# First patches on TensorE wait for patch weights alone; patch weights first in the load order, mask rows on ScalarE's DMA queue

**Profiler page.** One profiled execution on the slowest core, in us unless ns is written; L12 is line 12 of the kernel. 1 busy time (PEld: TensorE's weight loads), 2 busy tenths in 40 slices (PEclk: granted clock), 3 DMA queues, 4 the chain that ended last, 5 costly groups with the idle time before them and its releaser, 6 DMA issues. The chain is left out here.

```text
span 2474.7 us, 51930 instructions
## 1 busy us (share of the span) xinstructions
PE 1932.8 (78%) x16288; PEld 1609.9 (65%) x16289; DVE 1679.7 (68%) x4511; ACT 1052.6 (43%) x1724; POOL 1151.5 (47%) x2043
## 2 busy tenths in 40 slices
PE   2788988989898888889888898898842999998000
PEld 2667777777677677767767776776522999997000
DVE  2567777767676677767667776777523888886686
ACT  0134444444344344434434443444422766765223
POOL 1011444434444444434434443444462777777576
PEclk9899999999999999999999999999655999999555
DMA  4445555555455555545555454554215444443886
GB/s 142 130 121 144 144 151 157 139 146 154 127 151 145 140 140 149 147 132 136 157 138 143 134 157 129 146 155 118 74 46 189 163 167 156 168 160 130 330 319 262
DMA packets 190563, 379.49 MB, mean 153 GB/s; under 512 B 44256, under 2 KB 138080, under 8 KB 179680
## 3 DMA queue, kind: packets, MB, share of 16 engines
q1 hardware_dynamic: 153440, 319.19, 44.0%
q0 software_dynamic: 36864, 57.15, 7.4%
HBM read 235.36 MB, written 139.82 MB: 152 GB/s over the span
## 5 line engine op out<-in xcount | busy, mean ns | idle before, releaser
L647 PE MATMUL ps_tok<-w_tok,xk 128*98 128x192 f32 x3072 | 594.0, 338 | 77.5 <-DMA k_aug<-key_rows 44.6
L988 DVE TENSOR_REDUCE maxes<-ps_m 114x4 f32<-114x912 f32 x384 | 422.4, 1100 | 311.5 <-PE ps_m L698 307.8
L647 PEld LDWEIGHTS ps_tok<-w_tok,xk 128*98 128x98 f32 x3072 | 485.6, 169 | 123.8 <-issue 81.2
L547 ACT ACTIVATE probs<-ps_e 114x912 f32<-114x912 f32 x384 | 356.2, 928 | 366.7 <-PE ps_e L722 330.5
L471 POOL DMA_INDIRECT xs_d<-x2p,slot x256 | 293.6, 1147 | 72.3 <-issue 72.3
L1293 POOL DMA_INDIRECT o_d<-o_g,dest x256 | 258.2, 1008 | 88.1 <-issue 87.0
L698 PE MATMUL ps_m<-k_aug,q_aug 49*114 49x228 f32 x1536 | 154.1, 279 | 74.6 <-DMA k_aug<-aug_d 74.3
L400 POOL TENSOR_TENSOR var_eps<-mv,eps 114x2 f32<-114x2 f32 x64 | 12.5, 195 | 404.8 <-DVE mv L1029 404.8
L742 PE MATMUL ps_oy<-probs,v 114*32 114x228 f32 x3072 | 199.7, 380 | 1.2 <-DVE o_n L1007 0.6
L722 PE MATMUL ps_e<-q_aug,k_aug 50*114 50x228 f32 x1536 | 185.2, 320 | 17.4 <-issue 15.7
L722 PEld LDWEIGHTS ps_e<-q_aug,k_aug 50*114 50x114 f32 x1536 | 109.1, 179 | 102.0 <-issue 78.5
(11 more groups left out here) (244 smaller groups left out, 4992.1 us busy)
## 6 DMA issues: line engine op xcount, KB each, us to landing
xk<-in_x_k SPq DMA_DIRECT2D x64, 1176.0 KB, 5.2
aug_d<-qk_c SPq DMA_DIRECT2D x256, 171.0 KB, 3.2
xg<-xs_d SPq DMA_DIRECT2D x64, 544.0 KB, 3.7
q_aug<-aug_d SPq DMA_DIRECT2D x128, 171.0 KB, 4.1
k_aug<-aug_d SPq DMA_DIRECT2D x128, 171.0 KB, 4.1
parts<-o_d SPq DMA_DIRECT2D x19, 1152.0 KB, 6.9
q_aug<-aug_d SPq DMA_DIRECT2D x128, 85.5 KB, 3.1
k_aug<-aug_d SPq DMA_DIRECT2D x128, 85.5 KB, 3.9
```

The lines of the kernel that those rows point to most:

```text
L547: nc.scalar.activation(probs[:, t, pp:pp + 2].rearrange("p a e n -> p e a n"), pair_scores(ps_e), ACT.Exp, scale=SCALE).then_inc(s["exp_do ...
L647: mm = pe.matmul(ps_tok[0:PT, t * E:(t + 1) * E], xk[b][:, k, t * PT:(t + 1) * PT], w_tok[:, k, :], start=(k == 0), stop=(k == KC + KH - 1))
L988: nc.vector.tensor_reduce(maxes[im.par][:, t, :, pp:pp + 2], pair_scores(ps_m), AX.X, ALU.max).then_inc(s["max_read"], 1)
```

**Starting point.**

| | us |
|---|---|
| median of 3 runs (lowest to highest) | 2490.52 (2485.54 to 2491.5) |
| the profiled execution: its time | 2476.74 |
| its span in the trace | 2474.7 |
| busy in the span: PE / PEld / DVE / ACT / POOL | 1932.8 / 1609.9 / 1679.7 / 1052.6 / 1151.5 |
| mean granted TensorE clock, share of full speed | 0.909 |
| idle time of TensorE before the patch matmuls, all 64 images | 77.5 |

**Computes.**

```python
h = einsum('bnd,ed->bne', patches, proj_w) + proj_b       # patches of 5 shifted images
h = layer_norm(h) * gamma + beta
h = concatenate([h, txt], axis=1)                         # 196 + 32 tokens of 192
q, k, v = heads(layernorm(h) @ W)                         # 12 heads of 16
attn = einsum('bhnm', q, k) * SCALE
attn[..., 1:, 0] = finfo.min                              # the mask
h = h + softmax(attn) @ v @ Wproj.T
h = h + layer_norm(moe_top2(layernorm(h)) + layernorm(h))
```

**Patch.** The slab of the first shift and three of the other four are loaded first, into three buffers in place of two; the third buffer is a part of `probs_all` that nothing else holds at that time. Then come image 0, the halo weights and the identity; the last slab is issued after the first addition; biases, texts and image 1 follow, then the other weights as before. The 24 DMAs of the mask rows move from SyncE's queue, where they came last, to ScalarE's, where they come first, as soon as their constants are filled. Before its first matmul TensorE waits for the patch weights and the identity alone; its waits for the split weights, the mask rows and GpSimd's constants move to the first instructions that read them.

```diff
@@ -74,6 +74,7 @@
         self.pair = (k % 8) // 2
 
         self.live = not isinstance(self.n, int) or 0 <= self.n < B
+        self.opens = isinstance(self.n, int) and self.n == 0
 
 
 AGES = 10
@@ -145,7 +146,7 @@
         def borrowed(start, shape):
             return probs_all[:, start:start + math.prod(shape)].rearrange("p (a b) -> p a b", a=shape[0])
 
-        w_add = [borrowed(n * KC * E, (KC, E)) for n in range(2)]
+        w_add = [borrowed(n * E, (KC, E)) for n in (0, 6, 22)]
         wqk_f = borrowed(12 * E, (2, 2 * E))
         wv_f = borrowed(16 * E, (2, E))
         wp_f = borrowed(18 * E, (2, E))
@@ -199,7 +200,7 @@
         ps_oy = psum("ps_oy", [P, 512])
         ps_oz = psum("ps_oz", [P, 512])
 
-        names = """w_load center_in rows_in const_ready w_split
+        names = """w_load patch_in center_in rows_in const_ready w_split
             tok_done tok_biased stats1 rstd1 centred h_ready stats2 rstd2 xn_once xn_ready
             xn_turned xh_ready xl_ready qk_done qh_ready ql_ready v_done v_ready
             aug_stored max_scores max_read max_turned max_ready exp_scores exp_done
@@ -208,7 +209,7 @@
             stats3 rstd3 moved x2_once x2_ready x2_turned x2h_ready x2l_ready w1_done u_ready logits_done lg_ready
             route_in route_exp route_chain chosen_ready largest_ready pick_chain counts_done counts_ready slotted beta_added""".split()
         s = {n: sem(n) for n in names}
-        add_in = [sem(f"add_in{b}") for b in range(2)]
+        add_in = [sem(f"add_in{b}") for b in range(3)]
         x_in = [sem(f"x_in{b}") for b in range(2)]
         txt_in = [sem(f"txt_in{b}") for b in range(4)]
         q_in = [sem(f"q_in{b}") for b in range(2)]
@@ -243,18 +244,23 @@
                 sp.dma_start(h[im.oct][PT:TOK, :, :], txt[im.n].rearrange("(t p) e -> p t e", p=TT)
                                ).then_inc(txt_in[im.quad], 16)
 
+            def add(n):
+                sp.dma_start(w_add[n % 3], w_center[n + 1].rearrange("(t p) e -> p t e", p=P)).then_inc(add_in[n % 3], 16)
+
+            sp.dma_start(w_tok[:, 0:KC, :], w_center[0].rearrange("(t p) e -> p t e", p=P)).then_inc(s["center_in"], 16)
+            for n in range(3):
+                add(n)
             load_image(Image(0, 0, B), None)
-            load_image(Image(0, 1, B), None)
-            load_text(Image(0, 0, B))
-            load_text(Image(0, 1, B))
-            w(ident[:, :], ident_d)
-            sp.dma_start(w_tok[:, 0:KC, :], w_center[0].rearrange("(t p) e -> p t e", p=P)).then_inc(s["center_in"], 16)
-            for n in range(2):
-                sp.dma_start(w_add[n], w_center[n + 1].rearrange("(t p) e -> p t e", p=P)).then_inc(add_in[n], 16)
-            w(w_tok[:, KC:KC + KH, :], w_halo.rearrange("(t p) e -> p t e", p=P))
+            sp.dma_start(w_tok[:, KC:KC + KH, :], w_halo.rearrange("(t p) e -> p t e", p=P)).then_inc(s["patch_in"], 16)
+            sp.dma_start(ident[:, :], ident_d).then_inc(s["patch_in"], 16)
+            sp.wait_ge(s["sums"], 1)
+            add(3)
             w(tokb[:, :], tok_b)
             w(tokg[:, :], tok_g)
             w(tokbeta[:, :], tok_beta)
+            load_text(Image(0, 0, B))
+            load_image(Image(0, 1, B), None)
+            load_text(Image(0, 1, B))
 
             for dst, src in ((wqk_f, wqk), (wv_f, wv), (wp_f, wproj)):
                 w(dst[:, 0, :], src[0:P, :])
@@ -271,18 +277,6 @@
             w(tri[:, :], tri_d)
             w(rank[:, :, :], rank_d)
             w(token[:, :, :], token_d)
-
-            for n in range(2):
-                sp.wait_ge(s["sums"], n + 1)
-                sp.dma_start(w_add[n], w_center[n + 3].rearrange("(t p) e -> p t e", p=P)).then_inc(add_in[n], 16)
-
-            sp.wait_ge(s["const_ready"], 4)
-            for b in range(4):
-                for e in range(2):
-                    r = 64 * e + 48
-                    sp.dma_start(q_aug[b][r:r + 1].bitcast(F32), query_row[:]).then_inc(s["rows_in"], 16)
-                    for c in range(2):
-                        sp.dma_start(k_aug[b][r + c:r + c + 1].bitcast(F32), key_rows[:, c]).then_inc(s["rows_in"], 16)
 
             def store_qk(im):
 
@@ -362,7 +356,7 @@
                 sp.wait_ge(x2_out[b], 32 * (B // 4))
                 sp.wait_ge(sent[b], 16 * B)
 
-        W_TOTAL = (1 + 1 + 3 + 9 + 10) * 16
+        W_TOTAL = (3 + 9 + 10) * 16
         ROWS = 24 * 16
 
         @block.gpsimd
@@ -575,6 +569,14 @@
             def exp_router(im):
                 act.wait_ge(s["route_in"], im.half + 1)
                 nc.scalar.activation(r8[1][:], r8[0][:], ACT.Exp).then_inc(s["route_exp"], 1)
+
+            act.wait_ge(s["const_ready"], 4)
+            for b in range(4):
+                for e in range(2):
+                    r = 64 * e + 48
+                    act.dma_start(q_aug[b][r:r + 1].bitcast(F32), query_row[:]).then_inc(s["rows_in"], 16)
+                    for c in range(2):
+                        act.dma_start(k_aug[b][r + c:r + c + 1].bitcast(F32), key_rows[:, c]).then_inc(s["rows_in"], 16)
 
             act.wait_ge(s["w_load"], W_TOTAL)
             high(w1_h[:], w1_f[:], "w_split")
@@ -665,6 +667,8 @@
 
             def queries_keys(im, half):
                 i = im.n
+                if im.opens and half == 0:
+                    pe.wait_ge(s["w_split"], 8)
                 if half == 0:
                     pe.wait_ge(s["xh_ready"], i + 1)
                     pe.wait_ge(s["xl_ready"], i + 1)
@@ -689,6 +693,8 @@
 
                 i, q = im.n, im.quad
                 t, pp = g // 3, 2 * (g % 3)
+                if im.opens and g == 0:
+                    pe.wait_ge(s["rows_in"], ROWS)
                 if g == 0:
                     pe.wait_ge(q_in[im.par], 16 * Q_DMAS * (im.half + 1))
                 at_least(pe, s["max_read"], 6 * i + g)
@@ -801,6 +807,7 @@
 
             def counts(im, newer):
                 m = im.half
+                pe.wait_ge(s["const_chain"], 6 + EXPERTS)
                 pe.wait_ge(s["chosen_ready"], m + 1)
                 at_least(pe, s["counts_ready"], m)
                 if newer.live:
@@ -870,10 +877,8 @@
                 if at[4].live:
                     attend(at[4], 1)
 
+            pe.wait_ge(s["patch_in"], 32)
             pe.wait_ge(s["sums"], 4)
-            pe.wait_ge(s["w_split"], 8)
-            pe.wait_ge(s["const_chain"], 6 + EXPERTS)
-            pe.wait_ge(s["rows_in"], ROWS)
             run_steps(pe, B, step)
 
         @block.vector
@@ -893,8 +898,8 @@
             dve.wait_ge(s["center_in"], 16)
             for n in range(4):
                 at_least(dve, s["sums"], n)
-                dve.wait_ge(add_in[n % 2], 16 * (n // 2 + 1))
-                nc.vector.tensor_tensor(w_tok[:, 0:KC, :], w_tok[:, 0:KC, :], w_add[n % 2], ALU.add
+                dve.wait_ge(add_in[n % 3], 16 * (n // 3 + 1))
+                nc.vector.tensor_tensor(w_tok[:, 0:KC, :], w_tok[:, 0:KC, :], w_add[n % 3], ALU.add
                                         ).then_inc(s["sums"], 1)
 
 
```

**Predicted.** The prediction took the start, where the first matmul waits for the last mask-row DMA, to delay a TensorE-busy pipeline. Of 27 us gained there, 22 to 23 go through: 2490.5 - 22.5 = 2468 us, between 2460 and 2479.

**After the run.** The edit saved 0.89% of the run time.

| | before | after |
|---|---|---|
| time, median of 7 runs each (lowest to highest), us | 2490.52 (2477.92 to 2494.64) | 2463.81 (2458.09 to 2474.58) |
| ratio after / before | | 0.9911, 95% interval 0.9883 to 0.9938 |
| the profiled execution: its time / its span | 2476.74 / 2474.7 | 2463.81 / 2462.0 |
| TensorE's first matmul starts | 44.63 | 20.08 |
| second image's first matmul | 55.59 | 34.65 |

The account below looks back on a forecast made before the run.

Parts of the forecast that it names:

- The mask rows run beside the loads on ScalarE's queue: Kernel start: 24 mask-row issues, about 20 us on SyncE's queue, run on ScalarE's from about 5 to near 23 us.
- The first matmul starts near 17 us: TensorE's first patches wait only for patch weights, 4.8 MB at about 325 GB/s, and the last addition; before 44.63 us.
- The first image ends near 28 us and costs nothing: TensorE's first image: its 48 matmuls, 10.21 us, end near 28 us, before the second image can start.
- Behind the first image stand ScalarE's casts and VectorE's splits: Before the second image: casts start near 28.4 us, low parts end near 32, second image starts near 33, before 55.59.
- the two extra slabs: Weight loads: two more 768x192 slabs, 1.18 MB, stand ahead of the remaining weights and cost 3.6 us at 325 GB/s.
- The earlier start goes through whole: First-stage pipeline from about 130 us, TensorE busy 350.50 of 400 us, untouched: 22 to 23 us go through.
- The way to the other side: Kernel start: shared issuing path, mask rows delay weights 20 us, second image near 52 us, time near 2492 us.
- The lower clock: TensorE's broken-up start costs a few us of lower clock, counted only in the case ending near 2492 us.

**Why the prediction was right, and which terms were mis-sized.**

It forecast 2468 us, as 2490.5 less 22.5; 2463.81 was measured, and the ratio makes the gain 22.2 us. The main cause of the measured outcome is that TensorE's first image no longer waits for everything else. Its first matmul had waited until 44.63 us for the last of 24 mask-row DMAs; it now waits only for the patch weights, which come first, and starts at 20.08 us. The second image, whose start sets the pipeline's, moved from 55.59 to 34.65 us, and the first maximum scores from 83.44 to 63.01 us: 20.4 us. The pipeline behind carries this on: VectorE's bias still leads by 20.3 us at the sixth image and by 19.4 at the eleventh. To the end only the times follow it, with 15 to 29 us. With TensorE's three waits (for the split weights, GpSimd's constants and the mask rows) put back alone, the second image started at 45.05 us, the first maximum scores 9.3 us later than with the change. With these waits moved alone, loads and rows in the old order, it started at 41.57 us, as the last two slabs then held the first matmul until 31.03 us.

Point by point:

- *The mask rows run beside the loads on ScalarE's queue, from 5 to 23 us.* They ran from 4.62 to 23.31 us. That they take nothing from the loads was assumed and is wrong: with the rows put back on SyncE's queue alone the last weight was there at 26.7 us, with them on ScalarE's queue at 29.9 us.
- *The first matmul starts near 17 us, after 4.8 MB and an addition.* It started at 20.08 us; this term was 3 us too small. The last addition had to wait for its slab until 18.62 us. By then the queues had moved 5.4 MB where 4.8 had been counted, as loads issued behind the slab went along with it, and the rate from the start was 298 GB/s and not 325; with the rows on SyncE's queue the same addition started at 17.20 us, so 1.4 us of the miss came with the mask rows on the second queue.
- *The first image ends near 28 us and costs nothing.* It ended at 30.73 us, still ahead of the splits' end at 34.0 us, so the miss at the first matmul didn't reach the sum.
- *Behind the first image stand ScalarE's casts and VectorE's splits.* So it was. With the splits moved behind the first image's normalisation alone, the second image started at 31.62 us in place of 34.65. Their time was mis-sized: the casts were expected at 28.4 us and began at 29.86, the splits were expected to end near 32 us and ended at 34.0 (casts and splits together took 4.2 us where 3.6 had stood), the second image near 33 us and it started at 34.65. So the gain at the second image was 20.9 us where 22 to 23 us had been summed. Two errors partly cancel in it. The mask rows cost the loads 3.1 us where nothing had been put, and the two extra slabs cost 1.9 us (24.87 to 26.72 without the rows) where 3.6 had been. With the rows back on SyncE's queue the second image started at 31.51 us, 24.1 us ahead of the kernel before.
- *The earlier start goes through whole.* 20.4 of 20.9 us were left at 63 us. From there to the end the scatter of the executions hides several us: the ratio's interval, 15 to 29 us, holds both 20.4 and 22.5. That the measured 22.2 us lie so near to the forecast 22.5 is luck, as the start gained 20.4 to 20.9. The median difference of 26.7 us is larger than anything the start explains; no run here gives it a cause, and single executions of one kernel lie up to 17 us from its median.
- *The way to the other side: both queues share one issuing path and the rows hold up the weights by 20 us.* They do hold them up, but by 3.1 us: three weight loads took 2.2 us to issue where they take 1.7 without the rows, and 2.6 of the 3.1 us were there when the last weight was issued. The second image did not come near 52 us. The lower clock, for which only this way had a price, did come: behind a pause of 3.92 us the second image's matmuls took 7.42 us where they take 5.74 at the full clock, and 1.3 us of that reached the first image's chain.

**What to carry to other kernels.**

Read what the first matmul waits for, and put each of those waits at its first reader instead: moving three waits that stood too early, and no load, gave 14 of the 20.9 us at the second image. Then ask what the next engine does before it can read the first result; here VectorE's splits stood between the first and the second image, and the 24.6 us gained at the first matmul became 20.9. For a change of some 20 us in 2490, compare landmarks near the start in the traces, as executions of one kernel differed by up to 29 us.

**What was not expected of the hardware.**

Small transfers on a second queue are not free. Issues of weight loads on SyncE's queue, in the trace after, with 24 transfers of 5.3 KB going out on ScalarE's queue (start us, us):

```profile
17.54 2.23 SPq L233 DMA_DIRECT2D probs<-in_wv  x3
...
19.81 2.21 SPq L233 DMA_DIRECT2D probs<-in_wproj  x3
...
27.33 0.43 SPq L233 DMA_DIRECT2D token<-in_token  x1
```

With the rows on SyncE's queue behind them the same two groups of three took 1.73 and 1.74 us, and the last line's issue came at 24.69 us. The row transfers moved 0.13 MB, the loads of the first 27 us some 7.4 MB.

A short pause of TensorE cost more than itself. After 3.92 us of idling the second image's 34 matmuls took 7.42 us in the changed kernel, and again 7.42 us after 3.25 us (the mask rows back on SyncE's queue); they took 5.74 us where the pause was 0.81 us (the splits moved) or 0.74 (the kernel before). The windows of the trace after, of that stretch (columns as before, of the matmuls alone: PE, PEld, clock, DMA share, GB/s):

```profile
34.65:36.00 1.35, 1.35 (x8) 1.31 (x9) 0.88 0.50 199
36.00:38.00 2.00, 2.00 (x8) 1.78 (x7) 0.50 0.00 0
38.00:40.00 2.00, 2.00 (x11) 1.89 (x10) 0.73 0.00 0
40.00:42.10 2.10, 2.07 (x13) 1.75 (x11) 1.00 0.00 0
```

The granted clock fell to 0.50 behind the pause, which is 1.2 of 2.4 GHz, and was back at 1.00 by 40 us. With the splits moved it was 1.00 throughout that image. The Trainium skill, TensorE: Matmul & The Clock Gate, section "Part 1: The HAM clock gate", has these two levels, the lower one as the default, and says that activity releases the throttle. The trace agrees here, as the clock came back while TensorE worked without a gap. In the first image the record is of less use: it reads 1.00 throughout, but 6 matmuls fell in the 1.92 us from 20.08 us and 15 in the 2 us from 26 us. The first image's transposes had their input at 40.60 us and had to let the slower matmuls go first:

```profile
40.37 0.23 DVE L966 COPY xn<-xn 114x128 f32<-114x128 f32 x1
...
41.91 0.26 PE L657 MATMUL ps_ox<-ident,xn 114*128 114x114 f32 x1
```

So 1.3 us of the pause's cost reached the chain of the first image. With the splits moved the transposes came 4.3 us earlier (37.62 in place of 41.91 us), though their input came only 3.0 us earlier; 3.5 us of this were left at the first matmul of the queries and keys (40.45 in place of 43.97 us), as VectorE's later splits stand in between. That moving the splits gained 3.4 us at the first maximum scores and not the 2.9 us expected fits this.
